# Last part of a two-layer decoder: order of the engines' queues, and the root of its norm as a power on GpSimd

## The diff under test

- VectorE: adding the attention's output (`added_rows`) is parted from the statistics (`row_stats`), and signals `x1_read` of its own; the sum of group 3 stands ahead of the scaling of group 2. In the last loop, the result of tile s - 4 stands ahead of product s.
- TensorE: the turn of tile 0 waits for the sums that free its two banks, bank by bank, where it waited for the statistics of group 3. The turn of tile 1 stands ahead of the rows of group 2, down(1) and up(5) ahead of the rows of group 3, and the last loop is set anew. The turned rows of groups 2 and 3 share bank 7, and down of tiles 0 and 1 share bank 6.
- ScalarE: the four roots and the explicit loading of the tables for Ln and Exp are gone, and its queue follows TensorE's order.
- GpSimd: takes the root as (variance + eps) to the power of -0.5, two instructions for each group.

```diff
@@ -232,7 +232,7 @@
         t_r = [view("C", 28, [HID]), view("A", 16, [HID])]
         t_hqT = [view("A", 20 + 2 * i, [HB, 128], BF16) for i in range(2)]
         t_xsc, t_xrs, t_hsc, t_hrs, t_gsc, t_usc, t_dsc = [small[:, 8 * i:8 * i + 8] for i in (3, 4, 6, 7, 8, 9, 10)]
-        magic_col, unmagic_col = small[:, 40:41], small[:, 41:42]
+        magic_col, unmagic_col, root_col = small[:, 40:41], small[:, 41:42], small[:, 42:43]
 
         def tiles2(a):
 
@@ -240,7 +240,10 @@
 
         def xt_bank(g):
 
-            return tiles2(g if g < 2 else 4 + g)
+            return tiles2(g if g < 2 else 7)
+
+        def down_at(t):
+            return ps[:, 6 if t < 2 else 6 + t % 2, 0:D]
 
         def pair(a):
 
@@ -519,6 +522,12 @@
                     pool.wait_ge(step.sem, step.n)
                     pool.tensor_scalar(t_wq[i][:, HALF * c:HALF * c + HALF], w, MAGIC, None, ALU.subtract)\
                         .then_inc(sem("t_wq"), 1)
+            for g in range(4):
+                r = rstd[:, 2 * g:2 * g + 2]
+                pool.wait_ge(sem("ln_var"), 4 * 5 + g + 1)
+                step.on(pool.tensor_tensor(r, mv[:, 2 * g:2 * g + 2, 1], eps_col.to_broadcast([128, 2]), ALU.add))
+                pool.wait_ge(step.sem, step.n)
+                pool.tensor_tensor(r, r, root_col.to_broadcast([128, 2]), ALU.pow).then_inc(sem("ln_rstd"), 1)
 
 
         @block.scalar
@@ -946,12 +955,6 @@
             ln_turned(4, 0)
             ln_turned(4, 1)
 
-            def last_rstd(g):
-                act.wait_ge(sem("ln_var"), 4 * 5 + g + 1)
-                r = rstd[:, 2 * g:2 * g + 2]
-                after(act.activation(r, mv[:, 2 * g:2 * g + 2, 1], ACT.Ln, bias=eps_col))
-                act.activation(r, r, ACT.Exp, scale=-0.5).then_inc(sem("ln_rstd"), 1)
-
             def rounded_rows(g):
                 act.wait_ge(sem("t_xs"), g + 1)
                 for t in (2 * g, 2 * g + 1):
@@ -994,9 +997,6 @@
                 if (it, at) == (0, "head 1"):
                     ln_turned(4, 2)
                     ln_turned(4, 3)
-                if (it, at) == (5, "end"):
-                    last_rstd(0)
-                    last_rstd(1)
                 if (it, at) == (6, "head 3"):
                     rounded_rows(0)
                     rounded_rows(1)
@@ -1013,29 +1013,26 @@
             gated(2)
             rounded(0)
             gated(3)
-            exp_tables()
-            last_rstd(2)
             rounded(1)
+            turned_products(0)
             rounded_rows(2)
-            turned_products(0)
             turned_rows(2)
-            last_rstd(3)
+            turned_products(1)
             rounded(2)
             gated(4)
-            turned_products(1)
+            turned_products(2)
             rounded_rows(3)
             rounded(3)
-            turned_products(2)
             gated(5)
             turned_rows(3)
-            rounded(4)
             turned_products(3)
-            for s in range(6, NT + 2):
-                if s < NT:
-                    gated(s)
-                if s <= NT:
-                    rounded(s - 1)
+            for s in range(6, NT):
+                rounded(s - 2)
+                gated(s)
                 turned_products(s - 2)
+            for t in (NT - 2, NT - 1):
+                rounded(t)
+                turned_products(t)
 
 
         @block.tensor
@@ -1709,9 +1706,11 @@
             def turn_rows(g):
                 pe.wait_ge(sem("t_xr"), g + 1)
                 if g == 0:
-                    pe.wait_ge(sem("ln_var"), 4 * 5 + 2)
+                    pe.wait_ge(sem("x1_read"), 2)
                 if g == 2:
                     pe.wait_ge(sem("x1_free_act"), TURNS[1][("o", 7, 3)][2])
+                if g == 3:
+                    pe.wait_ge(sem("t_xT"), 3)
                 for k in range(KH):
                     for a in range(2):
                         last = pe.transpose(xt_bank(g)[:, k, 128 * a:128 * a + 128],
@@ -1745,9 +1744,9 @@
                 pe.wait_ge(sem("t_round"), t + 1)
                 if t >= 1:
                     pe.wait_ge(sem("t_hT"), t)
-                else:
-                    pe.wait_ge(sem("ln_var"), 4 * 5 + 4)
                 for k in range(HB):
+                    if t == 0 and k % 4 == 0:
+                        pe.wait_ge(sem("x1_read"), 3 + k // 4)
                     last = pe.transpose(ps[:, 2 + k // 4, 128 * (k % 4):128 * (k % 4) + 128],
                                         t_r[t % 2][:, 128 * k:128 * k + 128], ident[:, :])
                 last.then_inc(sem("t_htr"), 1)
@@ -1756,12 +1755,14 @@
                 pe.wait_ge(sem("t_hT"), t + 1)
                 if t == 0:
                     pe.wait_ge(sem("t_wq"), 12)
-                if t < 2:
-                    pe.wait_ge(sem("t_xT"), 3 + t)
+                if t == 0:
+                    pe.wait_ge(sem("x1_free_act"), TURNS[1][("o", 7, 3)][2])
+                elif t == 3:
+                    pe.wait_ge(sem("t_xT"), 4)
                 else:
-                    pe.wait_ge(sem("y_done"), t - 1)
+                    pe.wait_ge(sem("y_done"), t if t < 3 else t - 1)
                 for k in range(HB):
-                    last = pe.matmul(ps[:, 6 + t % 2, 0:D], t_hqT[t % 2][:, k, :], t_down_q[:, k, :],
+                    last = pe.matmul(down_at(t), t_hqT[t % 2][:, k, :], t_down_q[:, k, :],
                                      start=(k == 0), stop=(k == HB - 1))
                 last.then_inc(sem("t_dn"), 1)
 
@@ -1801,24 +1802,28 @@
 
             up(3)
             turn_products(0)
+            turn_products(1)
             turn_rows(2)
-            turn_products(1)
             gate(4)
             up(4)
             down(0)
+            turn_products(2)
             gate(5)
-            turn_products(2)
+            down(1)
+            up(5)
             turn_rows(3)
-            for s in range(5, NT + 3):
-                if s < NT:
-                    up(s)
-                if s + 1 < NT:
-                    gate(s + 1)
-                if s <= NT + 1:
-                    turn_products(s - 2)
-                if s == 5:
-                    down(1)
-                down(s - 3)
+            turn_products(3)
+            for s in range(6, NT):
+                gate(s)
+                down(s - 4)
+                up(s)
+                turn_products(s - 2)
+            down(4)
+            turn_products(6)
+            down(5)
+            down(6)
+            turn_products(7)
+            down(7)
 
 
         @block.vector
@@ -1861,6 +1866,7 @@
             after(dve.memset(head_rows, 0.0))
             for a in range(4):
                 dve.memset(head_rows[32 * a:32 * a + 1, a:a + 1], 1.0)
+            dve.memset(root_col, -0.5)
             dve.memset(magic_col, MAGIC)
             dve.memset(unmagic_col, -MAGIC)
             dve.memset(square_col, -0.25 * 3.0 ** 0.5)
@@ -2206,7 +2212,11 @@
             ln_scale(4, 3)
             def added_rows(g):
                 dve.wait_ge(sem("x1_out"), g + 1)
-                after(dve.tensor_tensor(x[:, 2 * g:2 * g + 2, :], tiles2(g), x[:, 2 * g:2 * g + 2, :], ALU.add))
+                dve.tensor_tensor(x[:, 2 * g:2 * g + 2, :], tiles2(g), x[:, 2 * g:2 * g + 2, :], ALU.add)\
+                    .then_inc(sem("x1_read"), 1)
+
+            def row_stats(g):
+                dve.wait_ge(sem("x1_read"), g + 1)
                 for t in (2 * g, 2 * g + 1):
                     last = dve.bn_stats(stats[:, t, :], x[:, t, :])
                 after(last)
@@ -2247,13 +2257,15 @@
 
             def result(t):
                 dve.wait_ge(sem("t_dn"), t + 1)
-                dve.scalar_tensor_tensor(out=x[:, t, :], in0=ps[:, 6 + t % 2, 0:D], scalar=t_dsc[:, t:t + 1],
+                dve.scalar_tensor_tensor(out=x[:, t, :], in0=down_at(t), scalar=t_dsc[:, t:t + 1],
                                          in1=x[:, t, :], op0=ALU.mult, op1=ALU.add).then_inc(sem("y_done"), 1)
 
             def beside_x1(it, at):
                 if (it, at) == (5, "end"):
                     added_rows(0)
+                    row_stats(0)
                     added_rows(1)
+                    row_stats(1)
                 if (it, at) == (6, "divide"):
                     scaled_rows(0)
                     scaled_rows(1)
@@ -2265,21 +2277,20 @@
             product(0)
             product(1)
             added_rows(2)
+            row_stats(2)
             product(2)
+            added_rows(3)
             scaled_rows(2)
-            added_rows(3)
+            row_stats(3)
             row_scales(2)
             product(3)
             scaled_rows(3)
             row_scales(3)
-            product(4)
-            result(0)
-            for s in range(5, NT + 3):
-                if s < NT:
-                    product(s)
-                if s == 5:
-                    result(1)
-                result(s - 3)
+            for s in range(4, NT):
+                result(s - 4)
+                product(s)
```

(2 more changed lines are left out.)

## The computation

```python
x = x + _L1_xattn_ref(_layernorm(x), ctx_1024, mask, Wq, Wk, Wv, Wo)
x = x + _L1_ffn_ref(_layernorm(x), w_gate, w_up, w_down)

def _layernorm(x, axis=-1, eps=1e-05):
    m = jnp.mean(x, axis=axis, keepdims=True)
    v = jnp.var(x, axis=axis, keepdims=True)
    return (x - m) / jnp.sqrt(v + eps)

# inside _L1_ffn_ref: 256 -> 1024 -> 256
def _quant_weight(w):
    scale = jnp.mean(jnp.abs(w)) + EPS
    return jnp.clip(jnp.round(w / scale), -1.0, 1.0), scale

def _quant_act(x):
    s = jnp.max(jnp.abs(x), axis=-1, keepdims=True) / 127.0 + EPS
    return jnp.clip(jnp.round(x / s), -128.0, 127.0), s

def _qlinear(x, w):
    wq, ws = _quant_weight(w)
    xq, xs = _quant_act(x)
    return jnp.einsum('bsi,oi->bso', xq, wq) * xs * ws

gate = jax.nn.silu(_qlinear(x, w_gate))
up = _qlinear(x, w_up)
return _qlinear(gate * up, w_down)
```

## Baseline

| | before |
|---|---|
| time, median of 3 runs (lowest to highest) | 893.24 us (892.5 to 893.51) |
| the profiled execution's own time; its span in the trace | 893.41 us; 891.5 us |
| busy: PE, DVE, ACT, POOL | 785.0, 534.6, 435.6, 289.2 us |
| mean granted TensorE clock | 0.966 of full |
| start of Silu for tiles 2, 3, 4, 5, 6, 7 | 843.94, 848.69, 862.06, 867.18, 874.49, 878.69 us |
| last result: start, duration | 888.59, 0.48 us |

### Its profile

How to read it: one execution, slowest core, us unless ns; L and a number is a source line. 1 busy time by engine, 2 the same in 40 slices (tenths; PEclk the granted TensorE clock), 3 DMA queues, 4 the chain that set the end, 5 groups by cost and what they waited for, 6 DMA issues and landing times.

```text
span 891.5 us, 13001 instructions
## 1 busy us (share of the span) xinstructions
PE 785.0 (88%) x5332; PEld 515.5 (58%) x5332; DVE 534.6 (60%) x653; ACT 435.6 (49%) x653; POOL 289.2 (32%) x142
## 2 busy tenths in 40 slices
PE   8687776776989899999999999999999799989977
PEld 3265443553445466656666776676776566656745
DVE  3699899999983343323632553438774544464575
ACT  3866766755515655555555222234663222233475
POOL 0089989899850000000001010111029991000000
PEclk9879799989999999999999999999999999999999
DMA  9676777778974000000001031406000000000001
GB/s 307 190 196 200 196 188 192 191 194 211 267 184 189 1 1 1 2 0 1 1 1 54 1 119 48 183 19 261 3 2 1 1 1 1 1 1 1 1 7 42
DMA packets 26523, 77.06 MB, mean 86 GB/s; under 512 B 3585, under 2 KB 10497, under 8 KB 25345
## 3 DMA queue, kind: packets, MB, share of 16 engines
q1 hardware_dynamic: 25696, 74.13, 28.7%
q0 software_dynamic: 768, 2.10, 0.7%
HBM read 68.75 MB, written 7.08 MB: 85 GB/s over the span
## 4 chain that ended last, share of the span: by engine, by line
PE 58%; DVE 12%; ACT 11%; DMA 10%; issue 5%; POOL 4%; DVEq 0%; POOLq 0%; ACTq 0%; SPq 0%
PE ps L1360 11%; PE ps L1276 10%; DMA region_b<-m_rows 7%; PE ps L1323 4%; PE ps L1457 4%; PE ps L1483 4%; PE ps L1348 3%; DMA region_c<-m_rows 3%; PE ps L1281 2%; PE ps L1067 2%; POOL region_c L469 2%; PE ps L1526 2%; DVE region_c L1936 2%; PE ps L1334 2%; DVE ps L1931 2%
## 5 line engine op out<-in xcount | busy, mean ns | idle before, releaser
L1276 PE MATMUL ps<-xnT,region_a 128*128 128x512 f32 x256 | 120.1, 599 | 3.0 <-ACT region_c L729 2.3
L469 POOL TENSOR_TENSOR region_c<-region_c,region_b 128x1024 f32<-128x1024 f32 x42 | 100.3, 2394 | 53.7 <-DVE region_c L1936 52.8
L1936 DVE TENSOR_TENSOR_SCAN region_c<-region_c,ps 128x1024 f32<-128x1024 f32 x43 | 97.9, 2283 | 1.9 <-DVE ps L1931 0.7
L486 POOL DMA_INDIRECT f_in<-xn,f_row x8 | 8.0, 996 | 266.8 <-DVE f_row L2047 265.0
L1360 PE MATMUL ps<-region_a,region_c 128*128 128x256 f32 x384 | 90.4, 382 | 0.1
L1360 PEld LDWEIGHTS ps<-region_a,region_c 128*128 128x128 f32 x384 | 72.4, 190 | 24.7 <-issue 16.3
L1276 PEld LDWEIGHTS ps<-xnT,region_a 128*128 128x128 f32 x256 | 47.2, 190 | 45.5 <-issue 35.8
L2013 DVE COPY region_b<-ps 128x512 f32<-128x512 f32 x32 | 21.5, 689 | 80.3 <-PE ps L1334 80.2
L1931 DVE TENSOR_TENSOR ps<-ps,region_c 128x1024 f32<-128x1024 f32 x52 | 62.9, 1210 | 4.5 <-POOL region_c L458 4.4
L1103 PE MATMUL ps<-region_b,sel_b 96*128 96x512 bf16 x104 | 33.9, 412 | 28.5 <-DVE region_c L1936 28.4
L469 POOL TENSOR_TENSOR region_b<-region_c 128x1024 f32<-128x1024 f32 x21 | 50.5, 2406 | 7.0 <-DVE region_c L1936 4.3
(11 more groups left out here) (258 smaller groups left out, 1624.9 us busy)
## 6 DMA issues: line engine op xcount, KB each, us to landing
region_b<-m_rows SPq DMA_DIRECT2D x43, 512.0 KB, 5.1
region_c<-m_rows SPq DMA_DIRECT2D x21, 512.0 KB, 5.0
xn<-m_brows SPq DMA_DIRECT2D x12, 512.0 KB, 5.6
region_a<-in_x_wo SPq DMA_DIRECT2D x2, 2048.0 KB, 11.0
m_rows<-region_b SPq DMA_DIRECT2D x4, 512.0 KB, 5.8
region_a<-in_x_wq SPq DMA_DIRECT2D x8, 256.0 KB, 8.6
region_b<-in_f_fc SPq DMA_DIRECT2D x1, 2048.0 KB, 7.9
region_b<-in_f_proj SPq DMA_DIRECT2D x1, 2048.0 KB, 12.3
```

Source lines behind the costliest of these rows:

```text
L469: pool.tensor_tensor(m_hc[u % 3], m_h[u % 3], m_cb[u % 3], ALU.mult).then_inc(sem("m_hc"), 1)
L1276: last = pe.matmul(b, w, xnT[:, k, cols(it)], start=(k == 0), stop=(k == KH - 1))
L1936: dve.tensor_tensor_scan(m_h[u % 3], m_da[u % 3].rearrange("p b t -> p (b t)"), inputs(u), 0.0, ALU.mult, ALU.add).then_inc(sem("m_scan"), 1)
```

## Timing with the edit

New time over old: 0.9941, so faster.

The changed kernel took 886.64 us (median of 20 runs, 884.78 to 891.39), the kernel before 892.64 us (median of 20 runs, 889.37 to 897.38). The ratio is 0.9941, with a 95% interval of 0.993 to 0.9953: about 5.3 us faster (892.64 x 0.0059).

A forecast was written before the change was run, and what follows sets the result against it. No engine is full in the last 45 us; queue order bounds it. Tile 7's gate 4.4 us earlier, less 1.2 for the tail, puts the last result some 3.2 earlier; hand-overs cost 0.3: 890.3 us, range 888.8 to 891.9.

The forecast's parts named there:

- the second down product: ScalarE's turn of tile 3 waits 3.48 us for it; moved ahead of the last row turn, the larger term.
- the count along the queues: New order followed with the durations of before: tile 7's gate at 874.3 instead of 878.69, 4.4 us earlier.
- The early part: TensorE's 2.57 us idle and two 1.28 us table loads go; about 0.8 us reaches tile 4's gate and up.
- The tail: At the end, the last rounding queues behind the turn of tile 6, giving back 1.2 us.
- The allowance for hand-overs: A few hand-overs between engines made too short in the count should cost 0.3 us.
- The power hides: GpSimd's add and power pair stays below 4.3 us; VectorE needs group 2's root about 4 us after the statistics.
- The rival of a slow power: Pair on GpSimd takes 9 us, group 2 is 5 us late, end about 895.0 us; chance of slower 0.06.

The follow-up runs named there:

- the later order alone: Kernel before with shared banks, down(1) and up(5) ahead of the last row turn and the change's last loops; roots, sums, early order kept: ratio 0.9983, stretch 38.64 us.

## Review

### Why the prediction was wrong

The direction was right and the mechanisms named were found in the trace, but the gain was nearly twice the forecast. The kernel was forecast 2.9 us faster, and was 5.3 us faster by the ratio of 0.9941. In the traces its last part, from VectorE's sum of group 2 to the start of the last result, took 40.69 us before and 35.23 after, 5.46 us less.

The main cause of the gain is the order of the queues, the early sums with it. With the sums signalled late again, the changed kernel's last part took 40.84 us, so the whole gain was gone. With the second down product put back behind the gate of tile 6 and the turn of tile 3 it took 38.02 us, and with the root back on ScalarE 36.37. These shares of 5.61, 2.79 and 1.14 us add to more than the gain, since some microseconds hang on several of them, and of the 5.61 some 2.8 are TensorE's clock, which fell in that run. On the kernel before, the shares are others: the power alone took 3.01 us off and the later order alone 2.05, because with the power alone the clock did not fall either.

**The step that failed** is the count along the queues, which made Silu of tile 7 start 4.4 us earlier. Measured from the sum of group 2, it started 5.99 us earlier (30.79 us behind the sum before, 24.80 after). The missing 1.6 us lie in three places:

- **The early part was sized too small (0.53 us).** The prediction let only 0.8 us of TensorE's idle time and of the table loads reach the gate and up of tile 4, since the rows of group 2 would hold them. They do hold them: the gate waits 0.78 us for ScalarE's copy of these rows. But that copy starts 0.94 us earlier against the sum, and the turn of tile 1 no longer stands between it and the gate, which starts 1.33 us earlier (11.76 us behind the sum before, 10.43 after). The tables have no part in this: the gate starts at 11.76 us with the power alone and at 10.43 with the root back on ScalarE. The argument also did not hold for the new order without the early sums: there the rounding of those rows queues behind the turn of tile 0, and with the sums late the whole wait of 2.56 us went through.
- **Whole durations were added (0.93 us).** From the gate of tile 4 to Silu of tile 6 (870.3 us in the prediction, which calls it the gate of tile 6; TensorE's own gate of tile 6 started at 868.92 before) the forecast leaves 11.44 us, and 10.51 were measured. The trace after shows the chain: on TensorE gate and up of tile 4, the first down and the turn of tile 2 without a pause, then on ScalarE seven rows without a pause, from 860.43 to Silu of tile 6 at 867.26. Those seven last 1.11, 1.08, 1.23, 1.10, 0.68, 1.11 and 1.24 us, together 7.55, but take 6.83 from start to start: on ScalarE an operation starts about 0.1 us before the end of the one ahead. With 1.90, 1.04 and 1.04 us for TensorE the whole durations add to 11.53 us, near the forecast's 11.44. The ends of TensorE's rows are modelled by the profile, so ScalarE's 0.72 us is the surer part. The sum is worked out from the trace of after; the prediction's own steps are not on record, so that they ran this way is likely and not shown. Of this overlap on ScalarE the Trainium skill states: "Back-to-back ACTIVATEs overlap by ≈ 93 ns" (ScalarE: Activation LUTs, What ACT_TABLE_LOAD costs); the trace's 0.10 us a row is near it.
- **From Silu of tile 6 to that of tile 7 (0.14 us).** The forecast leaves 4.0 us, measured are 3.86.

Two further terms of the sum were off:

- **The tail gives back less (0.67 us).** Forecast 1.2 us, measured 0.53 (9.90 us before and 10.43 after, from the last Silu to the last result). As forecast, the last rounding queues behind the turn of tile 6 and starts 1.60 us later against the last Silu. But before, the last turn on TensorE (885.23) had to wait for ScalarE's copy of tile 6, 1.14 us beyond the end of that rounding; after, it follows the rounding at once (878.17). This gives some 1.1 us back.
- **The allowance for hand-overs (0.3 us)** was added for hand-overs made too short, and took the forecast further off. The last one was short: the last turn's copy on ScalarE ends at 880.41 and the last down starts at 880.46.

What else the runs say of the forecast:

- **The second down product was right as a mechanism.** Before, ScalarE's turn of tile 3 waited 3.48 us for it. After the change it starts without a wait, and with the second down put back the wait returns with 2.94 us.
- **The clock was in the sum without being seen.** Between Silu of tiles 5 and 6 the granted clock was 0.77 before, part of the time at 1.2 GHz, after TensorE had idled 2.19 us for the last turned rows. The forecast names no clock: it set the new order, by the sum above counted without a slow stretch, against this measured time. The clock did hold after the change, but this is a gain of its own: with idle stretches of TensorE filled with matrix products whose output nobody reads, the old order took 1.67 us less. So of the 5.46 us, 1.67 are the clock's and 3.79 are what the change gains at full clock; of the 3.61 us between these two Silus, 1.67 and 1.94.
- **The power hides, as forecast.** Add and power took 0.20 and 0.69 us and ended 2.98 us ahead of the use. The rival of a slow power (895.0 us) did not come up.
- **The tables.** Of the two loads of 1.28 us only the second stood on the path, between the gate of tile 4 and its Silu, where the forecast has no entry for it: with the power alone in the old order Silu of tile 4 came 1.33 us earlier. The Trainium skill counts a switch of tables at a load of about 1283 ns and a drain of about 1380 ns (ScalarE: Activation LUTs, What ACT_TABLE_LOAD costs); the load agrees with the trace's 1.28 us, and no drain shows here: the operation ahead of the load ends at 860.75, the load starts at 860.77, and Silu follows at 862.06.

### What to carry to other kernels

When work is handed round between engines in many short steps, write down for each queue what a waiting call holds back, and do it anew after every reordering: a wait of 2.57 us, for signals that came later than the data, was estimated at under a microsecond in the old order, and left in the new one it cost the whole gain. Add start-to-start distances, not durations, when a chain is followed: here 10.51 us against 11.53. And look at TensorE's granted clock stage by stage: behind a wait of 2.19 us the fallen clock cost another 1.67, so a saving elsewhere may bring more than its own length if the clock then holds (here 1.33 us of saving came with 3.01 us of gain, in one trace).

### What the runs showed of the hardware that was not expected

- The same wait does not always bring the clock down. Ahead of the gate of tile 6 TensorE idled 2.19 us in both traces of the kernel before, and the clock fell behind it both times (0.77 and 0.79 of full over the stretches cut there). With the power alone it idled 2.12 us in the same place, in the same order, and the clock stayed at 1.00. Ahead of the first turned tile TensorE idled 2.57 us in the kernel before and the clock stayed at 1.00; in the changed kernel with late sums it idled 2.56 us there and, after a turn of 1.07 us, another 1.30, and behind this second wait the clock fell (0.55 over the next 1.8 us, then 0.50). What else decides it was not isolated.
- More TensorE work in idle time made the kernel faster: sixteen added 128x512 products shortened the stretch from 40.69 to 39.02 us.
- A power on GpSimd over 128x2 takes 0.69 us, in both calls that the trace after the change shows in the stretch, and an addition of the same shape 0.20 to 0.22 us.
